# Decoder kernel: context key and value weights folded into the query and output weights, bf16 split of the context moved into the first stage

### What does this kernel compute?

```python
v = values.reshape(N, -1, HEADS, HEAD_DIM)      # the context
k = keys.reshape(N, -1, HEADS, HEAD_DIM)        # the context again
q = queries.reshape(N, L, HEADS, HEAD_DIM)      # x after the first attention and layernorm
v = jnp.einsum('nlhd,ed->nlhe', v, Wv)
k = jnp.einsum('nlhd,ed->nlhe', k, Wk)
q = jnp.einsum('nqhd,ed->nqhe', q, Wq)
scores = jnp.einsum('nqhd,nkhd->nhqk', q, k) / jnp.sqrt(jnp.float32(EMBED))
attn = jax.nn.softmax(scores, axis=-1)
out = jnp.einsum('nhqk,nkhd->nqhd', attn, v).reshape(N, L, EMBED)
return out @ Wo.T + bo
```

### What was edited?

The stage ckv0 is gone. In out0 the query weight block is multiplied with the key weight block on TensorE before the first item; in out1 the value weight block is multiplied into the four row blocks of the output weight. So the cross attention takes the context itself as key and value. Its values are loaded from an input (`ctxv`, the context laid out by head group), its keys from the scratch `ck`, which now holds the three bf16 parts of the context. These parts are made in qkv0 as a side job: per item a load of 1500 KB into `cx`, the split by ScalarE (`side_head`, `side_middle`) and VectorE (`side_step`, one after each of the eight `fm` outputs), and three stores of 750 KB by GpSimd at the end of its step, which it waits for.

```diff
@@ -130,7 +130,8 @@
 
 
 def token_stage(nc, stage, steps, n, tk, cols, consts, xT=None, zs=None, wz=None, bz=None,
-                res=None, norm=False, y_out=None, y_in=None, fm=(), tm=(), turned=False, chain=False):
+                res=None, norm=False, y_out=None, y_in=None, fm=(), tm=(), turned=False, chain=False,
+                side=None, fold_fm=None, fold_z=None):
 
 
 
@@ -228,12 +229,33 @@
         dve_step = r.sem("dve_step")
         block = ctx.enter_context(nc.Block())
         n_const = 1 + 2 * sum(f[2] == VW for f in tm)
+        if side is not None:
+            side_in, side_out, side_n = side
+            cx = [r.sb(f"cx{w}", [128, C, side_n]) for w in range(2)]
+            cp = [[r.sb(f"cp{w}{k}", [128, C, side_n], BF16) for k in range(3)] for w in range(2)]
+            cx_loaded, cp_stored = by_parity("cx_loaded", 16), [Flow(r.sem(f"cp_stored{w}"), 48, 1, False) for w in range(2)]
+            side_act, side_dve, cp_free = flow("side_act", 2 * C), flow("side_dve", 2 * C), flow("cp_free", 1)
+        side_lead = lambda q: max(1, 2 * q)
+        side_rest = lambda q: 2 * q + 3 if q < C - 1 else 2 * C
+        folds = []
+        if fold_fm is not None:
+            turned_a, turned_b = (r.sb(f"turned{x}", [128, 128]) for x in "ab")
+            folds.append((fm_w[0][:, 0, :], turned_a, turned_b[:, :], 128))
+        if fold_z is not None:
+            turned_z, raw_z = r.sb("turnedz", [128, 128]), r.sb("raw_z", [128, C, D])
+            folds += [(wz_sb[:, c, :], turned_z, raw_z[:, c, :], D) for c in range(C)]
+        folded_mm, folded = r.sem("folded_mm"), r.sem("folded")
 
         fixed = [(ident[:, :], consts["ident"])]
+        if fold_fm is not None:
+            fixed += [(turned_a[:, :], fold_fm[0]), (turned_b[:, :], fold_fm[1])]
+        if fold_z is not None:
+            fixed.append((turned_z[:, :], fold_z))
         if nz:
-            fixed += [(wz_sb[:, :, :], chunked(wz)), (bz_sb[:, :], bz.rearrange("(p c) -> p c", p=128) if chain else rows_of(bz, tk))]
+            fixed += [((wz_sb if fold_z is None else raw_z)[:, :, :], chunked(wz)), (bz_sb[:, :], bz.rearrange("(p c) -> p c", p=128) if chain else rows_of(bz, tk))]
         for i, f in enumerate(fm):
-            fixed.append((fm_w[i][:, :, :], chunked(f[0])))
+            if fold_fm is None:
+                fixed.append((fm_w[i][:, :, :], chunked(f[0])))
             if f[1] is not None:
                 fixed.append((fm_b[i][:, :], f[1].rearrange("(p c) -> p c", p=128)))
         for i, f in enumerate(tm):
@@ -263,7 +285,7 @@
 
         @block.sync
         def _(sp):
-            for e in [z_loaded, y_loaded] + res_loaded + x_loaded + zT_loaded:
+            for e in [z_loaded, y_loaded] + res_loaded + x_loaded + zT_loaded + (cx_loaded if side is not None else []):
                 sp.sem_inc(e.sem, e.items * max(1, e.k))
 
             def load(it, s):
@@ -292,6 +314,10 @@
                     sp.wait_ge(K.mm_done.sem, K.mm_done.at(it, s - 2))
                     sp.nop(nofuse=True)
                     sp.dma_start(yT[s % 2][:, :, :], xT(it * 2 + s)).then_inc(x_loaded[s % 2].sem, 16)
+                if side is not None:
+                    sp.wait_ge(side_dve.sem, side_dve.at(it, s - 2))
+                    sp.nop(nofuse=True)
+                    sp.dma_start(cx[s % 2][:, :, :], side_in(it * 2 + s)).then_inc(cx_loaded[s % 2].sem, 16)
 
             load(0, 0)
             for i, (dst, src) in enumerate(fixed):
@@ -309,7 +335,7 @@
                 if f[2] == VW:
                     for w in range(2):
                         pool.memset(tm_o[w][i][:, :, :], 1.0).then_inc(const_set, 1)
-            for e in (y_free, fm_free, tm_free, res_ready):
+            for e in (y_free, fm_free, tm_free, res_ready) + ((cp_free,) if side is not None else ()):
                 pool.sem_inc(e.sem, e.items * e.k)
             if res is not None:
                 pool.wait_ge(w_loaded, 16 * len(fixed))
@@ -364,6 +390,13 @@
                 if back and tm:
                     pool.wait_ge(tm_stored.sem, tm_stored.at(it, s))
                     pool.sem_inc(tm_free.sem, 1)
+                if side is not None:
+                    pool.wait_ge(side_dve.sem, side_dve.at(it, s))
+                    pool.nop(nofuse=True)
+                    for part, dst in zip(cp[s % 2], side_out):
+                        pool.dma_start(dst(it * 2 + s), part[:, :, :]).then_inc(cp_stored[s % 2].sem, 16)
+                    pool.wait_ge(cp_stored[s % 2].sem, cp_stored[s % 2].at(it, 0))
+                    pool.sem_inc(cp_free.sem, 1)
 
             run(pool, step)
 
@@ -372,6 +405,10 @@
             for p in (F, K):
                 pe.sem_inc(p.mm_done.sem, 2 * max(1, p.NJ))
             pe.wait_ge(w_loaded, 16 * len(fixed))
+            for i, (dst, lhsT, rhs, cols_out) in enumerate(folds):
+                nc.tensor.matmul(K.ring[i][:, :cols_out], lhsT[:, :], rhs, start=True, stop=True).then_inc(folded_mm, 1)
+            if folds:
+                pe.wait_ge(folded, len(folds))
 
             def job(it, s, p, m):
                 kind, w, i = p.jobs[m]
@@ -446,9 +483,19 @@
 
         @block.scalar
         def _(act):
-            for e in (F.act_out, K.act_out, std_ready, part_act):
+            for e in (F.act_out, K.act_out, std_ready, part_act) + ((side_act,) if side is not None else ()):
                 act.sem_inc(e.sem, 2 * max(1, e.k))
             act.wait_ge(const_set, n_const)
+
+            def side_head(it, s, q):
+                if q == 0:
+                    act.wait_ge(cx_loaded[s % 2].sem, cx_loaded[s % 2].at(it, s // 2))
+                    act.wait_ge(cp_free.sem, cp_free.at(it, s - 2))
+                nc.scalar.activation(cp[s % 2][0][:, q, :], cx[s % 2][:, q, :], ACT.Copy).then_inc(side_act.sem, 1)
+
+            def side_middle(it, s, q):
+                act.wait_ge(side_dve.sem, side_dve.at(it, s, side_lead(q)))
+                nc.scalar.activation(cp[s % 2][1][:, q, :], cx[s % 2][:, q, :], ACT.Copy).then_inc(side_act.sem, 1)
 
             def transposed(it, s, p, m):
                 kind, w, i = p.jobs[m]
@@ -486,6 +533,12 @@
                         second_part(it, s, q - 1)
                 if back and NP:
                     second_part(it, s, NP - 1)
+                if side is not None:
+                    for q in range(C):
+                        side_head(it, s, q)
+                        if q > 0:
+                            side_middle(it, s, q - 1)
+                    side_middle(it, s, C - 1)
                 for m in range(n_tpy, K.NJ) if back else []:
                     kind, w, i = K.jobs[m]
                     if not K.on_act[m]:
@@ -503,10 +556,21 @@
 
         @block.vector
         def _(dve):
-            for e in (F.dve_out, K.dve_out, y_ready, var_ready, rope_ready, part_dve, t_out):
+            for e in (F.dve_out, K.dve_out, y_ready, var_ready, rope_ready, part_dve, t_out) + ((side_dve,) if side is not None else ()):
                 dve.sem_inc(e.sem, 2 * max(1, e.k))
             dve.wait_ge(w_loaded, 16 * len(fixed))
             dve.wait_ge(const_set, n_const)
+            for i, (dst, lhsT, rhs, cols_out) in enumerate(folds):
+                dve.wait_ge(folded_mm, i + 1)
+                nc.vector.tensor_copy(dst, K.ring[i][:, :cols_out]).then_inc(folded, 1)
+
+            def side_step(it, s, x):
+                q, j = side_order[x]
+                dve.wait_ge(side_act.sem, side_act.at(it, s, (side_lead, side_rest)[j](q)))
+                dst = cx[s % 2] if j == 0 else cp[s % 2][2]
+                nc.vector.tensor_tensor(dst[:, q, :], cx[s % 2][:, q, :], cp[s % 2][j][:, q, :], ALU.subtract).then_inc(side_dve.sem, 1)
+
+            side_order = [(0, 0)] + [x for q in range(1, C) for x in ((q, 0), (q - 1, 1))] + [(C - 1, 1)]
 
             def make_yT(it, s):
                 for c in range(C):
@@ -581,6 +645,8 @@
                                                     ALU.add, ALU.mult).then_inc(K.dve_out.sem, 1)
                         else:
                             nc.vector.tensor_scalar(dst, bank[:, :cols], fm[w][2], None, ALU.mult).then_inc(K.dve_out.sem, 1)
+                        if side is not None:
+                            side_step(it, s, m - n_tpy)
                         if w in split and col == ncol - 1:
                             q = pieces.index((c, w))
                             if q > 0:
@@ -2600,7 +2666,7 @@
     qT, kT, v = scratch("qT", [G * 128, T]), scratch("kT", [G * 128, T]), scratch("v", [G, T, 128])
     parts = lambda name, shape: [scratch(f"{name}_{i}", shape, BF16) for i in "hml"]
     q3, k3 = parts("q3", [G * 128, T]), parts("k3", [G * 128, T])
-    ck, cv = parts("ck", [G * 128, CTXN]), scratch("cv", [G, CTXN, 128])
+    ck = parts("ck", [G * 128, CTXN])
     pk, pv = parts("pk", [2 * HG * 128, PASTN]), scratch("pv", [2 * HG, PASTN, 128])
     wk, wv = parts("wk", [G * 128, T]), scratch("wv", [G, T, 128])
```

(15 more changed lines are left out.)

### Where does the old version spend its time?

One profiled execution on the slowest core, in us unless ns is written; L12 is line 12 of the kernel. 1 busy time (PEld: TensorE's weight loads), 2 busy tenths in 40 slices (PEclk: granted clock), 3 DMA queues, 4 the chain that ended last, 5 costly groups with the idle time before them and its releaser, 6 DMA issues. The chain is left out here.

```text
span 6308.9 us, 117508 instructions
## 1 busy us (share of the span) xinstructions
PE 5362.5 (85%) x38356; PEld 3757.2 (60%) x38356; DVE 2683.3 (43%) x5645; ACT 1886.0 (30%) x3796; POOL 1416.6 (22%) x2270
## 2 busy tenths in 40 slices
PE   8799765998489999967897799999998878857995
PEld 7566343554267777755566355555555766725774
DVE  1355543665311111124473366666664544730003
ACT  0355342554011110102351144444443212501111
POOL 1444332222310000011351111212122212631001
PEclk9899876999799999988778899999999989978997
DMA  3899465554222121223554355555564325634444
GB/s 105 230 266 267 132 202 133 129 127 116 60 103 98 68 102 68 94 91 110 111 114 139 98 130 131 137 136 130 130 136 123 106 75 114 129 81 148 149 147 134
DMA packets 736335, 804.39 MB, mean 127 GB/s; under 512 B 286236, under 2 KB 550944, under 8 KB 727968
## 3 DMA queue, kind: packets, MB, share of 16 engines
q1 hardware_dynamic: 655568, 608.25, 36.8%
q0 software_dynamic: 68832, 172.85, 9.6%
q10 hardware_dynamic: 11760, 21.11, 1.0%
HBM read 586.88 MB, written 214.91 MB: 127 GB/s over the span
## 5 line engine op out<-in xcount | busy, mean ns | idle before, releaser
L1494 DVE TENSOR_REDUCE rec_nmax<-rec_S 112x1 f32<-112x1024 f32 x512 | 627.0, 1225 | 387.9 <-PE rec_S L1377 379.2
L2429 PE MATMUL exp_ring<-exp_hT,exp_w 128*128 128x280 f32 x3072 | 731.8, 400 | 12.7 <-DVE exp_hT L2490 7.9
L2414 PE MATMUL exp_ring<-exp_xT,exp_w 128*128 128x280 f32 x3072 | 731.4, 401 | 4.5 <-DVE exp_o L2506 3.4
L2429 PEld LDWEIGHTS exp_ring<-exp_hT,exp_w 128*128 128x128 f32 x3072 | 581.2, 190 | 158.2 <-DVE exp_hT L2490 9.9
L2414 PEld LDWEIGHTS exp_ring<-exp_xT,exp_w 128*128 128x128 f32 x3072 | 584.6, 191 | 147.1 <-issue 4.5
L1454 ACT ACTIVATE rec_PT<-rec_ST 128x896 f32<-128x896 f32 x512 | 469.5, 917 | 425.0 <-PE rec_ST L1400 425.0
L1413 PE MATMUL rec_O<-rec_PT,rec_V 128*32 128x224 f32 x4096 | 486.2, 359 | 0.6 <-ACT rec_W L1464 0.6
L1416 PE MATMUL rec_O<-rec_PT,rec_ones 128*32 128x224 f32 x4096 | 486.2, 359 | 0.0
L1399 PE MATMUL rec_ST<-rec_Q,rec_K 96*128 96x224 bf16 x2048 | 439.2, 261 | 0.0
L1400 PE MATMUL rec_ST<-rec_Q,rec_K 98*128 98x224 bf16 x2048 | 437.6, 260 | 0.0
L1377 PE MATMUL rec_S<-rec_K,rec_Q 96*112 96x512 bf16 x1024 | 328.9, 403 | 5.5 <-DVE rec_nmax L1494 5.5
(11 more groups left out here) (377 smaller groups left out, 10295.9 us busy)
## 6 DMA issues: line engine op xcount, KB each, us to landing
exp_w<-in_w SPq DMA_DIRECT2D x64, 1024.0 KB, 9.1
rec_K<-scr_pk_h SPq DMA_DIRECT2D x192, 256.0 KB, 4.4
exp_w<-in_fc SPq DMA_DIRECT2D x32, 1024.0 KB, 8.7
exp_w<-in_pj SPq DMA_DIRECT2D x32, 1024.0 KB, 13.1
rec_K<-scr_pk_m SPq DMA_DIRECT2D x128, 256.0 KB, 4.1
rec_rows<-scr_pv SPq DMA_DIRECT2D x64, 512.0 KB
xat_K<-scr_ck_h SPq DMA_DIRECT2D x96, 187.5 KB, 3.5
rec_K<-scr_pk_l SPq DMA_DIRECT2D x64, 256.0 KB, 5.1
```

Source lines behind the costliest of these rows:

```text
L1494: nc.vector.tensor_reduce(nmax[i][:, a:a + 1], S[:, :, 0:ncb], mybir.AxisListType.XY, ALU.max, negate=True).then_inc(max_done.sem, 1)
L2414: ins = nc.tensor.matmul(bank[:, :hc], w1s[:, c, f * 128:(f + 1) * 128], xT[:, c, s * hc:(s + 1) * hc], start=(c == 0), stop=(c == C - 1))
L2429: ins = nc.tensor.matmul(bank[:, :hc], w2s[:, f, c * 128:(c + 1) * 128], hT[:, f, s * hc:(s + 1) * hc], start=(f == 0), stop=(f == FC - 1))
```

### How fast was the old version?

| what | value |
|---|---|
| median of three runs | 6272.35 us (6261.71 to 6299.69) |
| the profiled execution | 6310.5 us, span 6308.9 us |
| granted TensorE clock, mean | 0.917 |
| PE busy | 5362.5 us (85%) |
| DVE busy | 2683.3 us (43%) |
| ACT busy | 1886.0 us (30%) |
| POOL busy | 1416.6 us (22%) |
| DMA | 804.39 MB, mean 127 GB/s |

### What was predicted before the run?

Stages between barriers count by whole length; TensorE bounds qkv0, but DMA may take over with the side job. Terms -239 + 26 + 12 + 5 + 7 = -189 us give 6083 us, between 6045 and 6130 us.

### What happened to the run time?

Faster: a run takes 3.2% less time than it did.

The changed kernel takes 6086.31 us (median of four runs, 6060.55 to 6095.64) against 6280.73 us before (four runs, 6261.71 to 6299.69): a ratio of 0.9682, 95% interval 0.9641 to 0.9723, so 194 us less by the medians. The two profiled executions differ by 6308.9 - 6093.6 = 215.3 us; the one of before, 6310.5 us, was slower than each of its four timed runs.

| stage | before, us | after, us | difference |
|---|---|---|---|
| qkv0, with the side job after | 178.9 | 198.8 | +19.9 |
| att0 | 493.4 | 491.2 | -2.2 |
| out0 | 117.6 | 115.9 | -1.7 |
| ckv0 | 237.9 | 0 | -237.9 |
| xat0 | 526.8 | 525.8 | -1.0 |

The account below looks back on a forecast made before the run.

Parts of the forecast that it names:

- The removed stage: ckv0, between barriers: all 239 us from its first load to xat0's first key load leave the path.
- The middle of the first stage: qkv0 with the side job: DMA may take over from TensorE, 23 us per item, 26 us more in all.
- ckv0's mean rate of 177 GB/s: DMA rate of ckv0 at 5.6 MB per item, set against the 288 GB/s qkv0 would ask for in 19.7 us.
- their short packets: ckv0's value stores were in short packets and gone after the change, so 23 us per item was estimated for qkv0.
- The end of the first stage: End of qkv0: GpSimd stores in series, last side stores take 9 us to land, with their issue 12 us.
- The start: Start of qkv0: the first context load stands ahead of the weights and costs 5 us.
- The weight products: Starts of out0 and out1: the multiplied weights cost about 7 us.
- xat0 unchanged: xat0 should stay as it is, with the same products and the same bytes.
- The other side: qkv0: side job and matmuls don't overlap, it grows about 230 us, 6285 us, no gain; no separate chance given.

### Why was the prediction right in its time, and wrong in one step?

The main cause of the measured outcome: a stage that stood alone between two barriers, 237.9 us long, left the path, and what it left behind costs 19.9 us in the first stage and 6.1 us of weight products in out1. By the traces that is 237.9 - 19.9 - 6.1 = 212 us, and the small differences of the other stages make it 215.3 us in the whole; the medians say 194 us (ratio 0.9682, interval 0.9641 to 0.9723, which is 174 to 225 us).

**The removed stage, forecast 239 us: right**, 237.9 us. The prediction read only its length. The runs show what it was made of. With the value stores left out and the value product still computed the stage (ckv0) took 131.5 us, without the value product 119.9, without the key product too 112.9, and with the same split, loads and stores placed under the first stage's matmuls 19.9. So, taken away in this order, 106 us were the 48 stores of the values, 12 the value product, 7 the key product, 113 the split with its loads and stores, of which the overlap hides 93. The multiplications saved, 512 matmuls, were the smallest part, and the 7 us are no more than one stage differs between profiles: the same code of att0 took 491.2 to 499.0 us.

**The middle of the first stage, forecast 23 us per item instead of 19.7, 26 us in all: wrong.** This is the step that failed: the prediction let DMA pace the first stage once the split's loads and stores were added. TensorE stayed busy for 20.00 of 20 us at 289 GB/s, and the items didn't lengthen. The prediction took ckv0's mean rate of 177 GB/s for a sign of where DMA stops. It was no limit of DMA: with every side store made twice, TensorE was still busy for 20.00 of 20 us at 348 GB/s in one stretch and waited in those after it, where DMA ran full at 320 to 334 GB/s.

ckv0's mean rate was low since GpSimd waited for its value stores, which left from 125 partitions. When each was made as two, of 112 and 13 partitions, with the same bytes, the stage fell from 237.5 us (counted from its second load, as in every run) to 172.9, its mean rate rose from 183 to 251 GB/s, and GpSimd's wait for value stores to land fell from 66.8 to 5.9 us. That is 65 of the 106 us; the other 41 remain for stores of this size. Why a store from 125 partitions is slow stays open. The prediction had named their short packets and so took a better rate than ckv0's, 5.7 MB in 23 us or 248 GB/s, but one that was still derived from it and too low. Short packets remain a candidate, for the split also halved the value stores' packets, from 10,752 to 5,376. The number of DMA engines at work is the other.

Landing times alone can't decide it. The first stage stores its own values in the same 512-byte runs from 112 partitions. These stores landed after 2.9 us before the change, against 10.5 us for ckv0's from 125. But the same stores took 5.7 us once the split's traffic ran beside them, and ckv0's halves of 112 partitions took 7.9 us. So most of the gap between 2.9 and 10.5 is what else was in flight. The first stage's value stores, before (0 to 180 us), then after (0 to 195 us):

```profile
scr_v<-qkv_to POOLq DMA_DIRECT2D x16, 224.0 KB, 2.9
```

```profile
scr_v<-qkv_to POOLq DMA_DIRECT2D x16, 224.0 KB, 5.7
```

On the number of engines the Trainium skill has a rule ("DMA: Bandwidth & Descriptors", section "Why a DMA increments its semaphore by 16 and not by 1"): a transfer is spread over the largest number of DMA engines, at most 16, that divides the slowest dimension of both its sides, but some direct copies issued by GpSimd go over 16 all the same. By the rule 125 partitions would get 5 engines, 112 would get 16 and 13 would get 13, an estimate from that page. The direction agrees with the 65 us and with the DMA share at the stage's end, 0.60 with 125 partitions and 0.93 with the stores in two. But GpSimd issued these stores, so the exception may hold for them, and no run here shows how many engines one store had.

**The end of the first stage, forecast 12 us: too small**, 18.3 us. The last copy out of PSUM began at 172.8 us instead of 171.2, but the next stage's first load came at 198.8 us instead of 178.9. The mechanism was as forecast, GpSimd in series: value stores land, then side stores are issued, then land. The prediction left out that GpSimd would be late already at the last item, for it waits for both kinds in each item: it issued the last value store at 182.0 us instead of 172.4. With the side stores issued ahead of the value stores and the same bytes the next stage started at 181.9 us, 16.9 us earlier.

**The start, forecast 5 us:** the first matmul came at 18.3 us instead of 16.2, 2 us. **The weight products, forecast 7 us without a row:** out1 grew by 6.1 us, out0 didn't grow. **xat0 unchanged:** 525.8 us against 526.8.

The forecast 6083 us lies 3 us from the median, 6086.31, and that is partly luck. The terms came to -189 us where the same four stages (the removed one, the first, out0 and out1) show -213.6. Both lie inside the interval of the measurement, whose spread hides the 26 us that the failed step put in. The forecast also started from a median of 6272.35 us, 8 us under the 6280.73 measured beside the changed kernel.

**The other side, no overlap and 6285 us, didn't come** (its terms add up to 6287). ScalarE did wait 22.7 us in all for GpSimd to give side buffers back, and VectorE 22.8 us for ScalarE. Hardly any of it reached the matmuls: TensorE waited 0.4 us for VectorE in all.

### What carries over to other kernels?

A mean rate of a slow stage isn't the ceiling of DMA; look for the transfers that are slow in it, and what waits for them, before the rate goes into a sum. A like transfer elsewhere (same run length, other partition count) is a hint, but its landing time also depends on what else is in flight; here changing the stores alone, to 112 and 13 partitions, was the test, and it gave back 65 us. When a small elementwise job stands alone between barriers, its price is its loads, its stores and the waits for them to land (112.9 us here), and most of it (93 us) hid under a stage that matmuls bound and whose DMA had room. What is left shows at the end of the host stage, where the order in which one engine issues and awaits its stores decides: issue the early ones first and wait last, which was worth 16.9 us.

### What did the runs show of the hardware that was not expected?

The attention stage att1 with the projection out2 behind it, the same code in every run, took 380.8 us in the profile of before and 381.5 after. It took 417.7 us with only the value weights folded, 346.1 with the side stores issued early, 360.6 with them doubled, 333.1 with the split as a stage of its own, 332.8 with the value stores left out and 336.4 with them made in two. Its stretches differ in the granted clock. First with only the value weights folded, then with the split as a stage of its own:

```profile
2987.00:3027.00 40.00, 40.00 (x210) 27.84 (x210) 22.14 (x35) 18.04 (x32) 14.87 (x38) 0.50 0.47 92
...
3067.00:3107.00 40.00, 40.00 (x212) 27.38 (x210) 23.41 (x37) 18.03 (x31) 15.06 (x40) 0.50 0.58 111
```

```profile
2977.00:3017.00 40.00, 37.94 (x358) 26.66 (x356) 36.06 (x60) 29.84 (x52) 25.47 (x67) 1.00 0.87 173
3017.00:3057.00 40.00, 36.60 (x345) 26.02 (x344) 35.99 (x57) 28.96 (x51) 25.04 (x65) 1.00 0.78 159
```

At 0.50 (1.2 GHz) TensorE is busy for 40.00 of 40 us and gets through 210 matmuls; at 1.00 (2.4 GHz) it is busy for 37.94 us and gets through 358. A busy engine didn't bring the clock up within these stretches, and what decides in which executions this stage stays low is open: no run varied it. This 85 us range is larger than most of the terms above, which is why the stages were compared one by one and not the totals. On the clock the Trainium skill ("TensorE: Matmul & The Clock Gate", section "What's actually happening") says that "the default state is throttled, and activity releases the throttle"; the rows with 40.00 of 40 us busy at 0.50 differ from the plain reading of that sentence, and the rows decide.
